# Graph network, last stage: edge rows turned by transposes, ScalarE's loads issued after its copies, and eight more units in the early scatter

## The diff under test

`EARLY_UNITS` goes from 48 to 56. In the last stage's edge units ScalarE copies HS, scales x2 and copies Oe before it issues its five loads, and no longer after them. TensorE turns the edge rows with `transpose` and the flipped identity in place of a `matmul` with it.

```diff
-EARLY_UNITS = 48
+EARLY_UNITS = 56
@@ ScalarE, edges(t)
+                    if t.has(5, EU):
+                        await_unit(eng, edge_turned, t, 5)
+                        await_free(eng, edge_ready, t, 5)
+                        eng.activation(HS[0:D, t.slot(5)], pS[0:D, :], ACT.Copy).then_inc(hs_ready, 1)
+                    if t.has(4, EU):
+                        s, s2 = t.slot(4), t.slot(4, 2)
+                        u = EU - 1 - t.unit(4)
+                        await_unit(eng, e_.xf_ready, t, 4)
+                        await_free(eng, edge_turned, t, 4, 2)
+                        for g in range(GROUPS):
+                            mm = eng.activation(W[:, s2, GROUPS + g, 1], e_.xf[:, s, GROUPS + g], ACT.Copy,
+                                                scale=live[:, u, 1, g:g + 1])
+                        mm.then_inc(x2_ready, 1)
+                    if t.has(7, EU):
+                        await_unit(eng, out_ready, t, 7)
+                        await_slot_free(eng, scattered, t, 7, 16 * GROUPS)
+                        eng.activation(Oe[:, t.slot(7)].rearrange("p g d -> p (g d)"),
+                                       pO[t.slot(7, 2)][:, 0:GROUPS * D], ACT.Copy).then_inc(oe_ready, 1)
                     if t.has(0, EU):
                         i, s = t.unit(), t.slot()
                         u = EU - 1 - i
...
                                       a["edge_feats"].rearrange("f (u e) -> u f e", e=UNIT)[t.unit(3)]
                                       ).then_inc(side_loaded[s], 16)
-                    if t.has(5, EU):
...
-                                       pO[t.slot(7, 2)][:, 0:GROUPS * D], ACT.Copy).then_inc(oe_ready, 1)
                     if t.has(5, EU):
                         s2 = t.slot(5, 2)
                         await_unit(eng, edge_ready, t, 5)
@@ TensorE, edges(t)
                         for g in range(GROUPS):
                             to = (GROUPS - 1 - g) * P
-                            eng.matmul(pS[0:D, to:to + P], W[:, s2, g, 0], flip[:, :], start=True, stop=True)
-                            mm = eng.matmul(pD[:, to:to + P], W[:, s2, GROUPS + g].rearrange("p k d -> p (k d)"),
-                                            flip[:, :], start=True, stop=True)
+                            eng.transpose(pS[0:D, to:to + P], W[:, s2, g, 0], flip[:, :])
+                            mm = eng.transpose(pD[:, to:to + P],
+                                               W[:, s2, GROUPS + g].rearrange("p k d -> p (k d)"), flip[:, :])
                         mm.then_inc(edge_turned, 1)
```

## What the kernel has to compute

```python
h = relu(layernorm(x))                        # x: 100000 x 64 nodes; 50000 edges, sorted by dst
# layer 0: GATv2 attention, 4 heads, then a feed-forward, both with batch norms
x2 = segment_sum(alpha * xl[src], dst).mean(heads) + bias
z = batch_norm(h + x2);  y = batch_norm(z + relu(z @ W1 + b1) @ W2 + b2)
x = x + y
# layer 1: gated edges
h = relu(layernorm(x))
hp, Q, K, V = split(h @ W_kernel + W_bias, 4)
eta = sigmoid(Q[dst] + K[src] + edge_attr @ We + We_bias)
x = x + hp + segment_sum(eta * V[src], dst)
```

## Baseline

| | |
|---|---|
| time, median of three runs (lowest, highest) | 3781.54 us (3777.65, 3784.18) |
| the profiled execution: its time, its span | 3773.53 us, 3771.7 us |
| busy over the span: PE, DVE, ACT, POOL | 3157.1, 3078.2, 1854.6, 2248.5 us |
| 3000 to 3500 us (edge units of the last stage): PE, DVE, ACT busy | 434.08, 377.47, 241.97 us |
| the same stretch: scatters of GpSimd (four to a unit), granted clock | 205, 0.89 |
| a unit near 3504 us: granted clock from 3501.0 to 3504.2, 3504.2 to 3506.0, 3508.5 to 3511.2 | 0.96, 0.50, 1.00 |
| first stage: last operation of PE starts; first instruction of the second stage | 1483.72 us; 1485.33 us |
| second stage: PE idle until the DMA `Zt<-z_rows` (once) | 31.2 us |
| POOL busy in 1440:1460 and 1460:1480 | 13.43 us and 0.00 us |

### One profiled run, no edit

The page is one execution under the profiler, slowest core; times in us unless marked ns, Lnnn a source line. Parts: engine busy times, 40 slices in busy tenths (PEclk is TensorE's granted clock), DMA queues, the critical chain, the costliest instruction groups (busy, mean ns, idle before and its releaser), DMA issues. The chain is left out here.

```text
span 3771.7 us, 55606 instructions
## 1 busy us (share of the span) xinstructions
PE 3157.1 (84%) x14530; PEld 1576.3 (42%) x14530; DVE 3078.2 (82%) x4798; ACT 1854.6 (49%) x3876; POOL 2248.5 (60%) x1964
## 2 busy tenths in 40 slices
PE   5768999999999997996999975666766888888887
PEld 0013444444444444442444433444433444444444
DVE  8988999999999997663655659999975777777776
ACT  5655665555655553442555542333333444444444
POOL 6777777777777774774000008888877444444444
PEclk9999999999999998998999997888787888998888
DMA  7872222222223222542333336666653333333332
GB/s 229 248 237 77 79 75 78 78 76 78 76 77 78 73 71 81 169 131 83 109 111 108 111 98 188 201 201 201 200 163 99 108 105 103 109 105 103 105 103 65
DMA packets 364530, 451.91 MB, mean 120 GB/s; under 512 B 97655, under 2 KB 199270, under 8 KB 364374
## 3 DMA queue, kind: packets, MB, share of 16 engines
q10 hardware_dynamic: 178946, 258.12, 21.8%
q1 hardware_dynamic: 122708, 133.04, 11.3%
q0 software_dynamic: 62720, 58.88, 7.2%
HBM read 287.27 MB, written 167.99 MB: 121 GB/s over the span
## 5 line engine op out<-in xcount | busy, mean ns | idle before, releaser
L407 POOL DMA_INDIRECT Gr<-in_x,gidx x784 | 905.8, 1155 | 253.6 <-issue 224.5
L1248 POOL DMA_INDIRECT Gr<-y_rows,gidx x392 | 492.0, 1255 | 614.1 <-DMA gidx<-in_src_groups 494.9
L1259 POOL DMA_INDIRECT out_rows<-Oe,sidx x392 | 424.1, 1082 | 476.2 <-ACT Oe L1343 383.9
L941 ACT ACTIVATE R<-ps,b1c 128x512 f32<-128x512 f32 x294 | 202.9, 690 | 348.1 <-PE ps L1052 332.1
L1450 DVE TENSOR_TENSOR_SCAN HD<-sm,HD,ps 128x512 f32<-128x512 f32 x97 | 124.1, 1279 | 234.8 <-PE ps L1557 234.8
L1052 PE MATMUL ps<-XT,w 64*128 64x512 f32 x1176 | 293.9, 618 | 0.0
L1041 PE MATMUL ps<-R,w 128*64 128x512 f32 x1176 | 286.5, 608 | 1.1 <-ACT R L941 0.7
L990 DVE TENSOR_SCALAR R<-ps,b1c 128x512 f32<-128x512 f32 x294 | 220.5, 750 | 81.4 <-PE ps L1052 76.2
L463 PE MATMUL ps<-B,sel 128*128 128x512 f32 x392 | 195.0, 620 | 105.4 <-DVE B L738 105.4
L555 ACT ACTIVATE HT<-ps 128x512 f32<-128x512 f32 x98 | 58.5, 597 | 436.6 <-PE ps L473 434.5
L1543 PE MATMUL ps<-HS,wv 128*64 128x512 f32 x196 | 148.8, 852 | 145.7 <-ACT HS L1330 145.7
(11 more groups left out here) (200 smaller groups left out, 7681.1 us busy)
## 6 DMA issues: line engine op xcount, KB each, us to landing
X_nodes<-in_x ACTq DMA_DIRECT2D x196, 256.0 KB, 3.0
X_edges<-x_ends ACTq DMA_DIRECT2D x196, 256.0 KB, 2.7
z_rows<-hn ACTq DMA_DIRECT2D x98, 256.0 KB, 2.1
x_ends<-Gr SPq DMA_DIRECT2D x98, 256.0 KB
Zt<-z_rows SPq DMA_DIRECT2D x98, 256.0 KB
y_rows<-Y SPq DMA_DIRECT2D x98, 256.0 KB
Y_nodes<-y_rows ACTq DMA_DIRECT2D x98, 256.0 KB, 3.2
out_rows<-On ACTq DMA_DIRECT2D x98, 256.0 KB
```

The lines of the kernel that those rows point to most:

```text
L407: eng.indirect_dma_start(out=Gr[:, t.slot(), 2 * g + side, :], out_offset=None, in_=a["x"], in_offset=bass.IndirectOffsetOnAxis(ap=gidx[:, ...
L941: eng.activation(R[:, t.slot(1, 2), 0, k], pH[2 * k][:, :], ACT.Relu, bias=b1c[:, k:k + 1]).then_inc(relu_a, 1)
L1248: eng.indirect_dma_start(out=Gr[:, i % RING, g, :], out_offset=None, in_=y_rows, in_offset=bass.IndirectOffsetOnAxis(ap=gidx[:, EU - 1 - i ...
L1259: eng.indirect_dma_start(out=out, out_offset=bass.IndirectOffsetOnAxis(ap=sidx[:, i, g:g + 1], axis=0), in_=Oe[:, i % RING, g, :], in_offs ...
```

## Forecast, written ahead of the run

The prediction took a ring through ScalarE and TensorE to bound the last stage's unit, 7.8 us after the change. From 3781.5 us it took 196 for the units and 15 net for the scatters: about 3,570 us, range 3,540 to 3,612.

## Measured

Faster: a run takes 6.1% less time than it did.

The changed kernel takes 3550.81 us (median of four runs, 3549.84 to 3552.54) against 3779.6 us before on the same chip: a ratio of 0.9394, 95% interval 0.9378 to 0.941, 229 us less.

What follows compares the result with a forecast made beforehand.

Steps and rivals of the forecast that it cites:

- The ring, and that its 2.4 us of issuing leave it: Last stage: a ScalarE-TensorE ring bounds the 9.76 us unit; loads, 2.4 us, move behind the copies and out of it.
- the 4.4 us between copy and EX: Last stage, ScalarE: 4.4 us in which it waits for the projections, where the five loads were to go.
- The copy can only start early if the turned rows are there: Last stage, HS copy: an early start needs TensorE's turn of the edge rows to be finished.
- the halved turn: TensorE, last stage: halving sixteen passes takes 1.5 to 2 us off 3.1, so the turn ends before rstd.
- The next bound: Last stage: VectorE's 7.4 us a unit, and ScalarE's own work, about as much, bound the unit; 7.8 us taken.
- The 8.0 us: Ring left without loads: copy 0.6, projections 4.3, EX to rstd 3.0, about 8.0 us a unit.
- 196 us: Last stage: 98 units shortened by 2.0 us each, 196 us less.
- The scatter units: Eight more early units: late scatters 41 us less, ending a 31 us wait; first stage 16 us more; net 15 less.

## Looking back

### Why the prediction was right

The main cause: for each edge unit ScalarE issues five loads, which takes 2.4 us. They stood between rstd (the rows' reciprocal deviation, ScalarE's last operation in a unit) and the HS copy, in a ring that set the time of a unit: the copy, TensorE's projections (its products with HS and HD) and the gate (EX and what follows it to rstd). Behind the copies they are issued while ScalarE would wait for TensorE anyway. With that reorder alone the kernel took 3579.1 us against 3779.2, 200 of the 229 us; the unit went from 9.76 to 7.41 us.

- **The ring, and that its 2.4 us of issuing leave it: right.** From EX to the next copy were 5.3 us in the old order and are 3.0 with the reorder alone (3204.06 to 3207.04). VectorE's wait ahead of its HD scan fell from 234.8 to 8.2 us. That 9.76 less 2.4 is also 7.4 is a coincidence: at the full clock what is left of the ring takes 6.4 us (3210.35 to 3216.76), and the mean of 7.41 is set by VectorE, as shown below. One reading of the trace was off: the 4.4 us between copy and EX, said to be ScalarE's wait, are 3.2 us of wait (3.21 ahead of EX) and 1.2 of ScalarE's own work. The loads fit there even so. The Trainium skill ("Trainium Kernel Development and Optimization", Key Constraints) states that DMAs issued from the queues of several engines run on the same DMA engines, and that issuing from several at once saves only the sequencer's issue time. No run here moves an issue to another engine; the reorder shows what that issue time costs in the ring, 200 us with the same loads from the same engine.
- **"The copy can only start early if the turned rows are there", and it is the halved turn that has them there in time: this step failed.** With the flipped products kept, the turn of 3.0 us ran beside EX to rstd, also 3.0 us, and the copies waited 4.6 us for it in the whole execution. The transposes alone made the kernel slower, 3814.0 us; after the reorder they are worth 9 us (3569.9 against 3579.1, both with 48 early units). They shortened the turn by 2.1 us, from 3.0 to 0.9, where 1.5 to 2 were forecast.
- **The next bound: named, but taken 0.4 us too long.** The prediction gave 7.4 us for VectorE and about 8.0 for the ring that is left, and took 7.8. Measured are 7.41 us with VectorE busy for 99% of the time. One more row sum of 0.59 us on VectorE lengthened the unit by 0.55 and the kernel by 54 us, which shows that VectorE bounds it. The 8.0 us used projections of 4.3 us for all units. That is their time in a unit whose clock was at half for a part of them (0.50 from 3504.2 to 3506.0); at the full clock they take 2.7. VectorE's 7.4 was the right figure to take.
- **What was left out: the stop for Oe.** Oe holds the finished units until GpSimd scatters them to the output. GpSimd scatters none before its last gather, at about 2850 us, and four finished units fill Oe. The faster units reach that stop sooner and stand for 49.5 us in place of 27.0, which gives 22.5 us back. So 98 units at 2.35 us, 230 us, less 22.5 are about 208; from the last load of the second stage to the end the kernel did get 207.5 us shorter. With twelve buffers for Oe the stop vanished and the kernel took 3515.6 us. The two misses have opposite signs: 0.4 us a unit, 38 us in all, was forecast too little, and the 22.5 us were not taken off. That 196 us came within 12 of the measured 207.5 is in part luck.
- **The scatter units: right, with sizes a little off.** Forecast were 31 us of waiting gone, 16 us more in the first stage, net 15. The wait of 31.2 us went, and the second stage began 18.4 us later (1503.77 against 1485.33). The net was 16.1 us by the last load of the second stage, and 19.1 by the medians with 48 and with 56 early units (3569.9 against 3550.8).

### What to carry to other kernels

When no engine is full, find the ring that repeats with the unit, and count the issuing of DMAs in it: an issue is not counted as busy, yet it takes the engine's time. Move issues to where the engine waits for another anyway. Before an operation off the ring is made faster, ask what its engine does in the time that it wins; and once the unit is shorter, look for the next bound by busy time over the unit, and for buffers that fill before their consumer has started.

### What the runs showed of the hardware that was not expected

A faster operation on TensorE came with a lower clock and a slower kernel. With the transposes alone TensorE idled 3.26 us ahead of the projections in the unit looked at, and 335.7 us ahead of all of them (145.7 before). The granted clock of the stretch from 3000 to 3400 us was 0.83 (0.89 before), the first projection had a mean of 1039 ns (852 before), and the kernel took 35 us more; the projections' three groups were busy for 446.6 us against 405.7. No run separates the longer idle time from the transposes themselves as the reason. With the reorder alone TensorE never idled in the stretch, held 1.00, and the same projection took 627 ns.

Yet the changed kernel, at 0.92, has units as short in the mean as those at 1.00 (7.41 us both). One unit whose projections had a granted clock of 0.53 took 10.0 us from copy to copy, the next 6.4, and VectorE was busy for 99% of the stretch all the same. In these runs a lower clock on TensorE cost time where the ring or TensorE set the unit, and did not show in the mean where VectorE set it.
